# An attention and channel-filter kernel with every engine's order remade across image borders, one copy left on the DMA queue

## What was changed

All five engines get another order of work. TensorE interleaves the projections of the next image with the transposed scores of this one, splits the attention input into its high and its low part, puts the low part and the second scores later, and transposes g as the very last thing of an image. ScalarE makes the high probabilities before the full ones, takes over the rounding of x from GpSimd, and takes the next projection's rest at the end of an image; VectorE takes over one more copy of the output. The sync queue stores an image at the start of the next image's section, behind the next load and ahead of the copies of theta, which stay transfers. PSUM banks are dealt out anew: both halves of the theta and phi projection, g's second half and the second attention input share `tp_g_o_in_ps`.

```diff
-        def thetaphi_bank(par, h):
-            return turn_ps[par] if h == 0 else tp_o_in_ps
...
+        def thetaphi_bank(i, par, h):
+            return turn_ps[0] if is_first(i, par) and h == 1 else tp_g_o_in_ps
...
+            return turn_ps[par][:, 0:M]
 
         def o_in_bank(i, par, h):
-            return scores_ps[h][:, 0, :] if is_last(i, par) else tp_o_in_ps
+            if is_last(i, par):
+                return scores_ps[h][:, 0, :]
+            return turn_ps[1 - par] if h == 0 else tp_g_o_in_ps
 
         def out_bank(i, par, h, f):
-            if f == 0:
-                return turn_ps[par if h == 0 else 1 - par]
-            return tp_o_in_ps if h == 1 and is_last(i, par) else g_out_ps
+            if h == 0:
+                return turn_ps[par] if f == 0 else g_out_ps
+            if f == 1:
+                return turn_ps[1 - par]
+            return tp_g_o_in_ps if is_last(i, par) else g_out_ps
...
+            def theta_copy(i, par, h):
+                sp.wait_ge(theta_hi_ready, upto(2, i, par, h + 1))
+                cols = slice(h * HALF, (h + 1) * HALF)
+                sp.dma_start(theta_aug[K:2 * K, par, cols].bitcast(F32),
+                             theta_aug[0:K, par, cols].bitcast(F32)).then_inc(theta_copied[h], 16)
+
+            def store(i, par):
+                for h in range(2):
+                    for f in range(CT):
+                        sp.wait_ge(out_evacuated[h][f], upto(1, i, par, 1))
+                sp.dma_start(out_v[2 * i + par], y[:, par]).then_inc(y_stored[par], 16)
+
             def image(i, par):
-                if has_next(i, par):
-                    for h in range(2):
-                        copy_theta_high(*following(i, par), h)
                 if has_next_but_one(i, par):
-
                     for h in range(2):
                         sp.wait_ge(x_lo_ready[h], upto(1, i, par, 1))
                     load(i + 1, par)
+                if not is_first(i, par):
+                    store(*preceding(i, par))
                 if has_next(i, par):
+                    for h in range(2):
+                        theta_copy(*following(i, par), h)
                     x_edges(*following(i, par))
-
-                    sp.wait_ge(out_evacuated[1][1], upto(1, i, par, 1))
-                    sp.dma_start(out_v[2 * i + par], y[:, par]).then_inc(y_stored[par], 16)
...
-            def x_high(i, par, h):
-                cols = slice(h * HALF, (h + 1) * HALF)
-                pool.wait_ge(x_loaded[h][par], 16 * (i + par))
-                pool.wait_ge(x_used, upto(2, i, par, h - 3))
-                pool.sem_inc(x_buffer_free, 1)
-                nc.gpsimd.tensor_copy(x_hi[:, par, :, cols], x_raw[:, par, :, cols]).then_inc(x_hi_ready[h], 1)
-
             def prob_low(i, par, h):
 
                 pool.wait_ge(prob_hi_ready, upto(2, i, par, h + 1))
+                pool.wait_ge(prob_ready, upto(2, i, par, h + 1))
...
+            pool.wait_ge(x_loaded[1][1], 16)
+            nc.gpsimd.tensor_copy(x_hi[:, 1, :, HALF:HW], x_raw[:, 1, :, HALF:HW]).then_inc(x_hi_ready[1], 1)
             x_low(0, 1, 1)
 
             def image(i, par):
                 if has_next(i, par):
-                    prob_low(i, par, 0)
-                    pool.wait_ge(theta_lo_ready, upto(2, *following(i, par), 2))
-                    prob_low(i, par, 1)
+                    for h in range(2):
+                        pool.wait_ge(theta_lo_ready, upto(2, *following(i, par), h + 1))
+                        prob_low(i, par, h)
                 if has_next_but_one(i, par):
                     for h in range(2):
-                        x_high(i + 1, par, h)
                         x_low(i + 1, par, h)
...
                 act.wait_ge(x_loaded[h][par], 16 * (i + par))
+                if not is_second(i, par):
+                    act.wait_ge(x_used[h], upto(2, i, par, -2))
...
                 ni, npar = following(i, par)
-                ahead = has_next(i, par)
-                if ahead and not is_first(i, par):
-                    take_thetaphi_rest(ni, npar, 0)
+                gT_high(i, par)
+                probabilities_high(i, par, 0)
+                if has_next(i, par):
+                    theta_high(ni, npar, 0)
                 probabilities(i, par, 0)
-                probabilities_high(i, par, 0)
-                if ahead:
+                if has_next(i, par):
                     take_thetaphi_rest(ni, npar, 1)
-                    for h in range(2):
-                        theta_high(ni, npar, h)
+                probabilities_high(i, par, 1)
+                if has_next(i, par):
+                    theta_high(ni, npar, 1)
                 probabilities(i, par, 1)
-                probabilities_high(i, par, 1)
+                if not has_next(i, par):
+                    for h in range(2):
+                        o_in_high(i, par, h)
+                    for h in range(2):
+                        out_of_psum(i, par, h, 1)
+                    return
+                if has_next_but_one(i, par):
+                    x_high(i + 1, par, 0)
                 o_in_high(i, par, 0)
-                if ahead:
-                    exp_sums(ni, npar, 0)
-                else:
-                    o_in_high(i, par, 1)
-                out_of_psum(i, par, 0, 0)
-                if ahead:
-                    exp_sums(ni, npar, 1)
-                    ln_sums(ni, npar)
-                    gT_high(ni, npar)
-                out_of_psum(i, par, 1, 0)
-                out_of_psum(i, par, 1, 1)
+                for h in range(2):
+                    exp_sums(ni, npar, h)
+                ln_sums(ni, npar)
+                if has_next_but_one(i, par):
+                    x_high(i + 1, par, 1)
+                for f in (1, 0):
+                    out_of_psum(i, par, 1, f)
+                if has_next_but_one(i, par):
+                    take_thetaphi_rest(i + 1, par, 0)
...
             def image(i, par):
                 ni, npar = following(i, par)
                 if not has_next(i, par):
+                    gT_low(i, par)
                     for h in range(2):
                         prob_low(i, par, h)
                     for h in range(2):
                         o_in_low(i, par, h)
-                    out_of_psum(i, par)
+                    for h in range(2):
+                        out_of_psum(i, par, h, 0)
                     return
+                if is_first(i, par):
+                    gT_low(i, par)
+                sum_thetaphi(ni, npar, 0)
+                pool_phi(ni, npar, 0)
                 if not is_first(i, par):
-                    sum_thetaphi(ni, npar, 0)
-                pool_phi(ni, npar, 0)
+                    gT_low(i, par)
+                theta_low(ni, npar, 0)
+                pool_g(ni, npar, 0)
                 sum_thetaphi(ni, npar, 1)
                 pool_phi(ni, npar, 1)
-                pool_g(ni, npar, 0)
-                theta_low(ni, npar, 0)
                 split_phi(ni, npar)
                 theta_low(ni, npar, 1)
+                pool_g(ni, npar, 1)
                 maxima(ni, npar, 0)
                 o_in_low(i, par, 0)
                 maxima(ni, npar, 1)
-                pool_g(ni, npar, 1)
-                out_of_psum(i, par)
+                out_of_psum(i, par, 0, 1)
                 o_in_high(i, par, 1)
                 o_in_low(i, par, 1)
                 shifts(ni, npar)
-                gT_low(ni, npar)
+                out_of_psum(i, par, 0, 0)
                 for h in range(2):
                     shift_rows(ni, npar, h)
...
-                    if h == 1:
-                        pe.wait_ge(w2_ready, 1)
+                if is_second(i, par) and h == 0:
+                    pe.wait_ge(w2_ready, 1)
                 elif h == 0 and not is_first(i, par):
-                    pe.wait_ge(gT_lo_ready, upto(1, i, par, 0))
-                elif h == 1 and not is_first(i, par):
                     pe.wait_ge(o_in_lo_ready[1], upto(1, i, par, -1))
+                elif not is_first(i, par):
+                    pe.wait_ge(thetaphi_summed, upto(2, i, par, 1))
...
-                    pe.wait_ge(out_evacuated[0][0], upto(1, i, par, 0))
+                    pe.wait_ge(out_evacuated[1][1], upto(1, i, par, 0))
...
-                    pe.wait_ge(prob_hi_ready, upto(2, i, par, h - 1))
+                    pe.wait_ge(prob_ready, upto(2, i, par, h - 1))
...
-            def attention_input(i, par, h):
-
-                if h == 0 and has_next(i, par):
-                    pe.wait_ge(thetaphi_summed, upto(2, *following(i, par), 2))
+                last.then_inc(x_used[h], 1)
+
+            def attention_input_high(i, par, h):
+
+                if h == 0 and is_first(i, par):
+                    pe.wait_ge(g_pooled, 2)
+                elif h == 0 and has_next(i, par):
+                    pe.wait_ge(out_evacuated[0][0], upto(1, i, par, 0))
                 elif has_next(i, par):
```

(136 more changed lines are left out.)

60 lines of the change are left out of this document (18 added, 42 removed).

## The computation

```python
# x: (16, 256, 32, 32); theta_w, phi_w: (32, 256); g_w: (128, 256); o_w: (256, 128)
theta = einsum('bchw,kc->bkhw', x, theta_w).reshape(B, 32, 1024).transpose(0, 2, 1)
phi   = pool2(einsum('bchw,kc->bkhw', x, phi_w)).reshape(B, 32, 256)      # 2x2 max
beta  = softmax(einsum('bnk,bkm->bnm', theta, phi), axis=-1)
g     = pool2(einsum('bchw,kc->bkhw', x, g_w)).reshape(B, 128, 256)
o_in  = einsum('bcm,bnm->bcn', g, beta)
x     = gamma * einsum('bchw,kc->bkhw', o_in, o_w) + x
# then a circular filter of 27 taps over the 256 channels
out   = x + einsum('fc,bchw->bfhw', toeplitz(inhibition_filter), x)
```

## Where the time went without the edit

| what | value |
|---|---|
| time, median of 3 runs | 291.59 us (291.59 to 293.25) |
| profiled execution, its own time | 292.89 us |
| its span | 290.8 us |
| mean granted TensorE clock | 0.987 |
| TensorE matmul busy | 279.3 us, 96% |
| VectorE busy | 221.9 us, 76% |
| ScalarE busy | 208.3 us, 72% |
| GpSimd busy | 178.7 us, 61% |
| TensorE's share of the chain that ended last | 91% |

### One profiled run, no edit

How to read it: one execution, slowest core, us unless ns; L and a number is a source line. 1 busy time by engine, 2 the same in 40 slices (tenths; PEclk the granted TensorE clock), 3 DMA queues, 4 the chain that set the end, 5 groups by cost and what they waited for, 6 DMA issues and landing times.

```text
span 290.8 us, 4366 instructions
## 1 busy us (share of the span) xinstructions
PE 279.3 (96%) x1214; PEld 212.5 (73%) x1214; DVE 221.9 (76%) x388; ACT 208.3 (72%) x492; POOL 178.7 (61%) x100
## 2 busy tenths in 40 slices
PE   7698899999999999999999999999999999999985
PEld 4486677777777777777777777777777777777773
DVE  7967859778785977879697777859777795977752
ACT  3797676786967677697767769676776977677663
POOL 7055766848676684867668486766848676684200
PEclk9969999999999999999999999999999999999999
DMA  6640946467484636648463564846366484746233
GB/s 215 184 70 11 225 161 183 76 203 187 154 218 163 199 68 206 180 156 222 160 194 70 203 178 162 222 154 194 82 203 167 162 221 156 194 87 172 48 146 144
DMA packets 18137, 46.53 MB, mean 160 GB/s; under 512 B 2753, under 2 KB 3343, under 8 KB 16880
## 3 DMA queue, kind: packets, MB, share of 16 engines
q1 hardware_dynamic: 17772, 46.10, 55.8%
q10 hardware_dynamic: 276, 0.20, 0.2%
q0 software_dynamic: 80, 0.13, 0.1%
HBM read 17.37 MB, written 16.78 MB: 117 GB/s over the span
## 4 chain that ended last, share of the span: by engine, by line
PE 91%; DVE 4%; DMA 1%; ACT 1%; issue 1%; ACTq 0%; DVEq 0%
PE psY L821 9%; PE psV L718 5%; PE psV L832 5%; PE psY L832 5%; PE psY L693 5%; PE psY L694 5%; PE psY L695 5%; PE psV L694 5%; PE psV L693 5%; PE psV L695 5%; PE psY L825 5%; PE psY L718 4%; PE psX L758 4%; PE psV L837 3%; PE psZ L758 3%; PE psZ L772 3%
## 5 line engine op out<-in xcount | busy, mean ns | idle before, releaser
L358 POOL TENSOR_TENSOR prob_lo<-prob,prob_hi 128x1024 fp32r<-128x1024 f32 x30 | 71.9, 2395 | 63.8 <-DVE theta_aug L538 41.6
L345 POOL TENSOR_TENSOR x_lo<-x_raw,x_hi 128x1024 fp32r<-128x1024 f32 x30 | 72.1, 2403 | 13.3 <-DVE theta_aug L538 8.1
L417 ACT ACTIVATE psX<-psX,neg_max 128x256 f32<-128x256 f32 x64 | 28.5, 445 | 33.1 <-DVE neg_max L587 33.1
L446 ACT COPY y<-psV 128x512 f32<-128x512 f32 x32 | 18.9, 592 | 26.6 <-PE psV L837 26.5
L353 POOL CAST x_hi<-x_raw 128x1024 fp32r<-128x1024 f32 x28 | 29.1, 1038 | 13.7 <-PE psY L805 12.6
L605 DVE TENSOR_TENSOR theta_aug<-psZ,own_tile 16x512 fp32r<-16x512 f32 x32 | 20.5, 678 | 20.6 <-PE psZ L765 20.6
L417 ACT ACTIVATE psZ<-psZ,neg_max 128x256 f32<-128x256 f32 x64 | 29.5, 479 | 0.0
L532 DVE TENSOR_TENSOR thetaphi<-psY,thetaphi_rest 64x512 f32<-64x512 f32 x16 | 10.9, 683 | 17.7 <-ACT thetaphi_rest L397 17.6
L821 PE MATMUL psY<-prob_hi,gT_hi 128*128 128x512 f32 x60 | 23.6, 394 | 0.0
L821 PE MATMUL psY<-prob_hi,gT_lo 128*128 128x512 f32 x60 | 23.5, 391 | 0.0
L538 DVE TENSOR_TENSOR theta_aug<-thetaphi,theta_aug 32x512 fp32r<-32x512 f32 x32 | 21.8, 683 | 1.0
(11 more groups left out here) (150 smaller groups left out, 762.7 us busy)
## 6 DMA issues: line engine op xcount, KB each, us to landing
x_raw<-x SPq DMA_DIRECT2D x30, 512.0 KB, 5.2
out<-y SPq DMA_DIRECT2D x15, 1024.0 KB, 4.0
x_edge<-x_hi SPq DMA_DIRECT2D x64, 104.0 KB
x_edge<-x_lo SPq DMA_DIRECT2D x32, 104.0 KB
theta_aug<-theta_aug SPq DMA_DIRECT2D x30, 64.0 KB, 2.0
x_raw<-x SPq DMA_DIRECT2D x4, 256.0 KB, 4.0
out<-y SPq DMA_DIRECT2D x4, 256.0 KB, 2.1
band_rev<-ring SPq DMA_DIRECT2D x2, 128.0 KB, 4.0
```

The source lines that it names most:

```text
L345: nc.gpsimd.tensor_tensor(x_lo[:, par, :, cols], x_raw[:, par, :, cols], x_hi[:, par, :, cols].bitcast(F32), ALU.subtract).then_inc(x_lo_r ...
L358: nc.gpsimd.tensor_tensor(prob_lo[:, h], prob[:, h], prob_hi[:, h].bitcast(F32), ALU.subtract).then_inc(prob_lo_ready, 1)
L417: last = nc.scalar.activation(tiles[:, t, :], tiles[:, t, :], ACT.Exp, bias=neg_max[:, col:col + 1], accum_out=exp_sum[:, col:col + 1])
```

## Measured

Faster: a run takes 3.4% less time than it did.

The changed kernel takes 282.26 us (281.89 to 283.37, 4 runs) against 292.16 us before; the ratio is 0.9663, with a 95% interval of 0.9619 to 0.9707. That is faster, by 9.9 us.

What follows compares the result with a forecast made beforehand. The prediction took TensorE to bound the kernel: 0.35 us less per image, 5 us over 14 images, and about 0.5 us from the start-up and the end, for 286.4 us, within 283.5 to 291.5.

Steps and rivals of the forecast that it cites:

- I expect 0.35 us less per image: TensorE's list, each image: closing small gaps between matmuls saves 0.35 us, over 14 images 5 us.
- a dense image at 16.1 us: TensorE, one image without gaps: wide matmuls 14.8 us, scores some 1.1, transposes and shift row 0.2.
- 0.6 to 0.7 us of gaps: TensorE, one image: the part of about 16.8 us that is gaps, beyond the 16.1 us estimated for dense matmuls.
- the gaps that it had in view: TensorE at the scores: start 0.34 instead of 0.23 us behind the last edge matmul; first four take 0.66 us.
- an image takes about 16.8 us: TensorE before the change: 157 matmuls in 35 us, 75 to an image, so about 16.8 us an image.
- About 0.5 us more from the start-up and the end: Kernel's start-up and end, where two engines share the last copies: about 0.5 us saved beyond the images' 5 us.
- What moves has room: Other engines: ScalarE goes from 12.5 to 14.0 us an image of 16.4, GpSimd loses 2.1 us, VectorE gains 0.6.
- The way to the other side: Theta copy lands 1.2 us or more late each image, TensorE waits: about 300 us; slower by over 1% had chance 0.13.
- More unrelated matmuls lie between a projection and the scores that need it: TensorE's new order, ahead of the scores: one reason given for expecting 0.35 us less per image.

## Looking back

### Why the prediction was wrong

The direction was right, and so was the mechanism: TensorE's gaps close. The size was not: 286.4 us in a range of 283.5 to 291.5 was forecast, and 282.26 us were measured, a gain of 9.9 us instead of 5.2.

- **The main cause.** TensorE bounds the kernel, and the new lists take out its short waits on results that another engine has only just made. An image in the middle of the run took 16.92 us before and takes 16.20 now; 14 images make 10.15 of the 10.3 us by which the profiled execution is shorter. From start to start, three places make up the 0.72, to 0.01: the scores, wanted as VectorE finishes phi and theta, lose 0.40 us in the kernel before; the low attention product, wanted as VectorE finishes its input, loses 0.26 and 0.09 in images by turns, 0.18 in the mean; and the two transposed scores in a row, each wanted as VectorE finishes a shift row, together with the two transposes of g and the matmul behind those, take 0.15 us less in the new order, of which the transposed scores alone show 0.09 (1.12 us before, 1.03 now). With two of these taken out of the kernel before, by two moves in TensorE's list and one swap in VectorE's, and nothing else changed, it took 283.95 us and 16.41 us an image; nearly all of the rest, 0.19 us, is a wait of the next projection on VectorE's low part of g. With the waits at the transposed scores and the low product put back into the changed kernel, it took 288.28 us and 16.60 us an image.
- **The step that failed: "I expect 0.35 us less per image".** It measured 0.72. The prediction estimated a dense image at 16.1 us, and the new one comes within 0.1 of that, so the floor was right. It then took half of the distance to it, about what is lost at the scores, although it had named 0.6 to 0.7 us of gaps. The low product and the transposed scores are not among the gaps that it had in view: their rows show no idle time, only starts 0.26 to 0.38 us apart where 0.23 is dense, and weight loads that wait on VectorE 5.2, 5.4 and 4.5 us in total over the run. (The forecast's terms, 14 times 0.35 and 0.5, also make 286.2 us from 291.59, where 286.4 was written.)
- **A smaller error in the same sum: "an image takes about 16.8 us".** It took 16.92 us, from one shift matmul to the next. The count of 157 matmuls in 35 us takes in those that are cut by the window's edges; at 75 an image and 16.92 us there are 155 starts in it. That is 0.12 us an image, 1.7 us over 14 images, and it made the gaps look smaller than the 0.8 us that they were against a dense 16.1.
- **"About 0.5 us more from the start-up and the end".** The span shows 0.15, but of two large parts: the start-up gained 2.3 us, and the end lost 2.1. Of the 2.3, 0.8 lie ahead of the first shift matmul, where the profiled execution of the kernel before ran at half the clock for 6.8 us and the changed kernel's did not; how much of the 0.8 is the new order's stays open. The other 1.5 lie in the first whole image, at full clock in both. In the last image TensorE runs 0.8 us longer, behind waits on ScalarE's output copy, VectorE's shift row and the low part of g, and the time from its last matmul to the end grows from 3.3 to 4.6 us, as the four last stores land in a median of 2.9 us instead of 2.1. Neither the start-up nor the end was tried by itself.
- **"What moves has room": right.** ScalarE's forecast was 14.0 us an image; it shows 13.7 (29.61 of 35 us, times 16.20). Where x is rounded does not matter here: with that work back on GpSimd the kernel took 282.59 us, with ScalarE 27.9 us less busy.
- **The way to the other side, a late theta copy: it did not come.** The second copy was issued 5.5 us into an image and wanted at 8.5, where 5.7 and 8.6 had been forecast; with both copies made by ScalarE instead, the kernel took 282.23 us, the same. The copy as a transfer costs nothing. (The price set on that way, 15 times 1.2 us on top of 286.4, makes 304.4 us, where about 300 was written.)
- **"More unrelated matmuls lie between a projection and the scores that need it": not enough by itself.** The three moves in TensorE's list alone made the kernel before slower, 300.84 us, since VectorE's list then made it wait 0.77 us an image and GpSimd's low part of x 0.60. With VectorE's order put in step it took 290.65 us, and GpSimd's part still cost 0.45.

The Trainium skill, in "Perfetto Trace Analysis", section "Identifying the Most-Contended Engine", advises to judge how near TensorE is to its peak by its arithmetic rate and the busy share of its weight loads, and not by the busy share of its matmuls. This case agrees on the weight loads: from before to after the matmuls' share went from 96% to 95% and the loads' from 73% to 77%, and only the second points the way that the time went.

### What to carry to other kernels

Where one engine is "busy" throughout, lay its starts beside each other: a start that comes late, on a row without idle time, is a wait, and the sum of such excesses over one period, taken between two rows that occur once in it, is the most that closing them can give. Count it whole before discounting it. In these rows a matmul kept the dense pace where its input was ready before the matmul ahead of it started, as its weight load runs then. And when one engine's list is moved, walk through the lists of those it waits for: here three moves closed 0.7 us of gaps an image in one list and opened 1.37 us of waits on two others.

### What the hardware showed that was not expected

- A wait at the seam costs beyond the wait. The first matmul behind it is followed by the next after 0.34 us instead of 0.23, so that data late by hardly anything still cost 0.11 us. It was so behind VectorE in the kernel before (151.67 to 152.01), and behind VectorE again with three matmul groups of that kernel moved (155.60 to 155.94).
- The wait sits with the weight load: it starts together with its matmul there (both at 151.67), and otherwise with the matmul before. The Trainium skill, in "TensorE: Matmul & The Clock Gate", section "Architectural detail: the array is 16× 32×32, not 1× 128×128", says that the queue can pull weight loads ahead of matmuls in flight; these rows agree for loads that nothing holds.
- Narrow matmuls leave a gap without any wait. Behind the two transposes of g, 128 columns wide, the following wide matmul is followed after 0.32 us (155.17 to 155.49 in the kernel before, where the copy that it waits for had ended 1.2 us earlier); a weight load takes 0.19 us there and a transpose only 0.07. In the new order the transposes stand ahead of the transposed scores, whose first two take 0.57 us instead of 0.46. There both causes meet: the load also stands 0.05 us behind VectorE's shift row in every image. The transposes and the two matmuls behind them take 0.73 us now; before, with no wait, the same pattern took 0.69 (0.14 for the transposes, then 0.32 and 0.23), so the wait is worth about 0.04 us by estimate from these rows.
- A store of 1 MB just ahead of a small copy did not delay it as a rule. The first of an image's two 64 KB copies is issued 2.3 to 2.5 us behind the store, and landed after 2.0 to 2.3 us in 13 of the 14 images that have a store ahead of it; once it took 3.9 (issued at 56.71, against at most 2.5 in the kernel before), for a cause that stays open. The scores that read it started at 61.82.
